# Cross-attention scores: heads in their own 64 rows of TensorE instead of pairs with zero blocks

## The chip, the cores and the metric

One Trainium2 chip with 8 cores. The program runs on all 8 at once, each with its own two of the 16 batches, and nothing is exchanged between them. The time is device microseconds of the slowest core.

## What is computed

The reference is one block of three layers on x (16 batches, 64 tokens, 256 channels). What matters here is the first, cross-attention to a context of 1601 rows with 192 channels:

```python
q = (layernorm(x) @ q_w + q_b)          # 16 heads of 16
kv = ctx @ kv_w + kv_b                  # 1601 keys and values
attn = softmax(q * hd ** -0.5 @ k.T)    # 16 heads, 64 x 1601
x = x + (attn @ v) @ proj_w + proj_b
```

Self-attention over the 64 tokens and a two-layer linear network with weights of its own on each core follow; they make up the tail, from about 88 us on.

## The kernel before

A core has B = 2 batches of N = 64 queries, H = 16 heads of HD = 16. Keys are computed in float32 and split into bfloat16 parts `k_hi` and `k_lo`, queries into `q_hi` and `q_lo`, with head and dimension on the partitions. Scores are the sum of three products (hi by hi, lo by hi, hi by lo). For that SP's queue copies keys to `k_flat`, seen as `k_stack`: for each of the 8 pairs of heads, 96 rows (hi, lo, hi of 32 rows each, L352) with the 1601 keys as columns. `q_stack` has the same 96 rows, and for each pair two blocks of 64 columns, one for each head, in which the rows of the other head are zero. They come out of a selection with the identity (`q_select`, L801) and a scaling by `row_scale` (L559 on ScalarE, L1055 on VectorE, four operations each).

The work of a batch goes in three steps.

- **Maxima** (`a_unit` L752, `a_max` L1064): a unit gives the scores of a pair, (head, query) on 128 partitions, against half of the keys, 800 or 801 columns in two matmuls. VectorE takes the maximum along the row. There are 16 units (`A_UNITS`).
- **Turn** (`max_split`, `max_turn` L761, `max_row` L564): the negated maxima are split in two bfloat16 parts, laid as columns 96 and 97 of `max_hl`, and turned by eight transposes into rows 96 and 97. ScalarE copies these two rows into `q_stack`. The same rows of `k_stack` hold ones. One memset and two transfers from ScalarE's queue fill them (L455, L608, L610), so the transposed product comes out with the maximum already subtracted.
- **Transposed scores and output** (`b_tile` L772, `exp` L574, `pv_tile` L789): for each of KT = 13 tiles of 128 keys, 8 matmuls over 98 rows give keys by (head, query), 1024 columns in two banks. ScalarE takes the exponential, and 32 float32 matmul instructions in four column blocks add the product with values and ones to `o_ps`.

The order on every engine is written out. `PHASE_X` puts the maxima of batch 0 among the last values of batch 0 and the keys and values of batch 1 (`KV_PER_A` says how many after each unit). `PHASE_YZ` then gives for each tile of batch 0 the transposed scores, the units of maxima of batch 1 (`A_PER_TILE`) and the output of the tile before, with the second turn ahead of the last tile, and after that the tiles of batch 1. Two buffers (S0, S1) take turns in X and three in what follows.

Around it: VectorE begins with a memset of `warm` and then waits for weights (L1090) and context (L1032). GpSimd splits the context of batch 1 (L439 to L445), then makes `vb_rows` (L472) and the fills behind it. SP's queue issues one transfer after the other, each in about 0.6 us. In batch 1, `stack_k(1, 0, j)` alternates with the four parts of `w1`, and `stack_k(1, 1, j)` follows (L383 to L389). GpSimd needs `w1` for its split in L501, which waits for VectorE's bias product (L1135).

Of the kernel before, what the change touches and what calls it, by code (L numbers as in the profile page):

```python
# [28 lines left out]
P = 128  # L29
# [19 lines left out]
STACK = 96  # L49
STACKM = STACK + 2  # L50
# [7 lines left out]
HALF_KEYS = [HALF, S - HALF]  # L58
# [32 lines left out]
KV_PER_A = [1, 1, 0, 1, 1, 1, 1, 1, 1, 0, 1, 1, 1, 1, 1, 1]  # L91
# [17 lines left out]
A_PER_TILE = [1, 1, 1, 1, 1, 1, 1, 2, 2, 2, 1, 0, 0]  # L109
# [18 lines left out]
def build(nc, x, ctx, wkv_k, wkv_v, wq, wkqvT, wp, wprojT, wproj, w1, w2T, small, rows, consts, out):  # L128
    with ExitStack() as st:
# [40 lines left out]
        k_flat = sb("k_flat", [STACKM, 2, PAIRS * S], BF16)  # L170
# [4 lines left out]
        q_stack = sb("q_stack", [STACKM, 2, PAIRS, 2, N], BF16)  # L175
        probs = sb("probs", [P, PROBS, H * N])
        max_part = sb("max_part", [P, PAIRS, 2])
        neg_max = sb("neg_max", [P, PAIRS])
        max_hl = sb("max_hl", [P, PAIRS, STACKM], BF16)
# [96 lines left out]
        ones_in = sem("ones_in")  # L276
# [11 lines left out]
        STEPS = ("identb norm0 rstd0 xn0 xT0_ps xT0 q_ps q_hi q_lo q_sel q_bank0 q_bank1 causal_b "  # L288
# [26 lines left out]
        def q_parts(bank, h, b):  # L315

            dst = q_stack[0:STACK, b, 4 * bank:4 * bank + 4, h, :]
            return dst, s_ps[0][0:STACK, 512 * bank:512 * bank + 512].rearrange("r (a b n) -> r b a n", a=4, b=B)[:, b]

# [7 lines left out]
        def _(sp):  # L327
# [40 lines left out]
            keys_ready(0, STACK_K[0])  # L368
            for j in range(PAIRS // 2):
# [33 lines left out]
        def _(pool):  # L403
# [49 lines left out]
            nc.gpsimd.memset(max_hl[:, :, :], 0.0).then_inc(fills, 1)  # L453
            pool.wait_ge(fills, 4)
            nc.gpsimd.memset(k_flat[STACK:STACKM, 0, 0:S], 1.0).then_inc(fills, 1)  # L455
            pool.wait_ge(fills, 5)
# [12 lines left out]
            pool.wait_ge(rest_done[1], CHUNKS)  # L469
            pool.wait_ge(small_in, 16)  # L470
# [50 lines left out]
        def _(act):  # L521
# [31 lines left out]
            def q_stacked():  # L553

                act.wait_ge(done["q_sel"], 1)
                for h in range(2):
                    for b in range(B):
                        dst, src = q_parts(0, h, b)
                        nc.scalar.activation(dst, src, ACT.Copy, scale=row_scale[0:STACK, h:h + 1]  # L559
                                             ).then_inc(done["q_bank0"], 1)  # L560

            def max_row(b):
                act.wait_ge(max_turned, b + 1)
                copy(q_stack[STACK:STACKM, b, :, :, :].rearrange("r a h n -> r (a h n)"),  # L564
                     m_bf[STACK:STACKM, :]).then_inc(max_rows, 1)

# [37 lines left out]
            act.wait_ge(const_in, 16)  # L604
            q_stacked()
            act.wait_ge(fills, FILLS)
            first_row = k_flat[STACK:STACKM, 0, 0:S].rearrange("r (a s) -> r a s", a=1)
# [745 lines left out]
```

## Time and profile before

| | us |
|---|---|
| median of the 2 runs shown (115.28, 117.6) | 116.44 |
| the profiled execution | 117.08 |
| its span, slowest core (core 0) | 115.3 |
| spans of cores 0 to 7 | 115.3, 112.6, 112.3, 113.7, 112.7, 111.3, 112.0, 112.6 |
| TensorE matmul, weight load | 99.1 (86%), 70.9 (61%) |
| VectorE, ScalarE, GpSimd | 76.2 (66%), 62.3 (54%), 42.1 (37%) |

TensorE has 1570 matmuls and as many weight loads. Weight loads overlap matmuls. A busy TensorE isn't one at its peak, since matmuls are pipelined and their ends modelled, so distances between starts say more than durations. The share of busy time is a mean over stages with different limits. An idle stretch marked "issue" is one in which the engine waited for nothing that the profile shows. Instructions reach each engine by DMA too; these packets have queues of their own in the DMA view, marked "instruction".

### The profile page before, as it was taken

How to read it: one execution, taken by the hardware profiler on the slowest of the kernel's cores; microseconds unless marked ns; L12 is line 12 of the kernel's file. 1: busy time of each engine (PE TensorE's matmuls, PEld its weight loads, DVE VectorE, ACT ScalarE, POOL GpSimd, SP SyncE). 2: the span in 40 equal slices, each digit the busy share in tenths (PEclk: the TensorE clock that was granted, in tenths of full speed). 3: DMA queues.
4: the chain of work that ended last, by engine and by line, in shares of the span. 5: the costliest groups of instructions: out<-in, count | busy, mean ns of one | idle time of the engine just before them, and what ended most of it. 6: DMA issues, size and time to landing. Idle time of an engine off the chain costs nothing.

```text
span 115.3 us, 3646 instructions; the slowest of 8 cores (111.3 to 115.3 us)
## 1 busy us (share of the span) xinstructions
PE 99.1 (86%) x1570; PEld 70.9 (61%) x1570; DVE 76.2 (66%) x128; ACT 62.3 (54%) x97; POOL 42.1 (37%) x48
## 2 busy tenths in 40 slices
PE   5856489989799899999949999899997999989860
PEld 2222247966366367765537577698886778858640
DVE  0202799179889999777616986099994319849651
ACT  4214956775344344477616637989997223666200
POOL 7484959888336000200005950004960006300010
PEclk9999999999999999999999999999999999999999
DMA  3899977996677789999985510000000000000001
GB/s 94 168 227 285 298 270 126 244 260 132 176 173 168 165 117 261 206 215 212 209 205 188 138 53 6 6 0 9 6 6 0 6 0 0 0 6 0 0 0 45
DMA packets 9474, 13.48 MB, mean 117 GB/s; under 512 B 1364, under 2 KB 7636, under 8 KB 9458
## 3 DMA queue, kind: packets, MB, share of 16 engines
q1 hardware_dynamic: 9424, 13.16, 48.2%
q8 instruction: 12, 0.20, 0.7%
q10 hardware_dynamic: 34, 0.10, 0.5%
q14 instruction: 4, 0.03, 0.1%
HBM read 8.10 MB, written 0.13 MB: 71 GB/s over the span
## 4 chain that ended last, share of the span: by engine, by line
PE 49%; DVE 17%; issue 16%; DMA 7%; ACT 6%; SPq 2%; POOL 1%; POOLq 0%; DVEq 0%
PE o_ps L789 10%; PE s_ps L772 10%; DVE max_part L1064 8%; DMA ctx_f<-ctx 7%; PE s_ps L752 6%; PE s_ps L736 6%; DVE k_lo L1040 4%; ACT probs L574 3%; PE o_ps L736 2%; PE m_ps L736 2%; PE o_ps L701 2%; ACT k_hi L535 2%; PE m_ps L701 1%; PE s_ps L701 1%; SPq L330 1%
## 5 line engine op out<-in xcount | busy, mean ns | idle before, releaser
L1064 DVE TENSOR_REDUCE max_part<-s_ps 128x1 f32<-128x800 f32 (+1 forms) x32 | 30.5, 985 | 7.0 <-PE s_ps L752 7.0
L574 ACT ACTIVATE probs<-s_ps 128x1024 f32<-128x1024 f32 (+1 forms) x26 | 25.7, 1027 | 9.5 <-PE s_ps L772 9.2
L789 PE MATMUL o_ps<-probs,v_ones 128*32 128x64 f32 (+1 forms) x832 | 16.5, 222 | 2.9 <-issue 2.4
L789 PEld LDWEIGHTS o_ps<-probs,v_ones 128*32 128x32 f32 (+1 forms) x832 | 12.8, 109 | 7.7 <-issue 6.0
L752 PE MATMUL s_ps<-k_flat,q_stack 96*128 96x512 bf16 x64 | 15.8, 335 | 1.7 <-DVE max_part L1064 1.5
L772 PE MATMUL s_ps<-q_stack,k_flat 98*128 98x128 bf16 (+1 forms) x208 | 15.1, 220 | 0.3 <-ACT q_stack L523 0.2
L772 PEld LDWEIGHTS s_ps<-q_stack,k_flat 98*128 98x128 bf16 (+1 forms) x208 | 11.8, 99 | 2.3 <-ACT q_stack L523 0.7
L701 PE MATMUL s_ps<-ctx_hl,wkv_hi 128*128 128x400 bf16 (+1 forms) x24 | 6.5, 333 | 2.9 <-DVE k_lo L1040 1.5
L752 PEld LDWEIGHTS s_ps<-k_flat,q_stack 96*128 96x128 bf16 x64 | 5.1, 98 | 5.6 <-issue 2.8
L736 PE MATMUL s_ps<-wkv_hi,ctx_hl 128*128 128x256 bf16 x42 | 7.7, 273 | 0.0
L407 POOL TENSOR_TENSOR rstd<-rstd,mhalf 128x1 f32<-128x1 f32 x3 | 2.2, 722 | 14.0 <-DVE rstd L1021 14.0
L523 ACT ACTIVATE v_ones<-s_ps 128x512 f32<-128x512 f32 x7 | 4.1, 598 | 4.9 <-PE s_ps L736 4.3
L494 POOL TENSOR_SCALAR k_lo<-w2T_sb 128x2048 bf16<-128x2048 f32 x1 | 1.9, 1901 | 12.8 <-DMA k_flat<-k_hi 12.8
L535 ACT ACTIVATE k_hi<-s_ps,small_sb 128x400 bf16<-128x400 f32 (+1 forms) x8 | 4.5, 592 | 3.2 <-PE s_ps L701 3.2
L1040 DVE SCALAR_TENSOR_TENSOR k_lo<-s_ps,small_sb,k_hi 128x400 bf16<-128x400 f32 (+1 forms) x8 | 4.9, 630 | 1.8 <-ACT k_hi L535 1.8
L501 POOL TENSOR_SCALAR w2T_sb<-ctx_f 128x2048 bf16<-128x2048 f32 x1 | 1.9, 1901 | 11.4 <-DVE k_hi L1135 11.4
L523 ACT ACTIVATE ctx_hl<-ctx_f 128x400 bf16<-128x400 f32 (+2 forms) x4 | 2.8, 704 | 5.4 <-DMA ctx_f<-ctx 5.4
L701 PEld LDWEIGHTS s_ps<-ctx_hl,wkv_hi 128*128 128x128 bf16 x24 | 2.1, 97 | 5.6 <-ACT ctx_hl L523 1.9
L736 PE MATMUL s_ps<-wkv_lo,ctx_hl 128*128 128x256 bf16 x28 | 5.3, 272 | 0.0
L851 PE MATMUL s_ps<-warm 128*128 128x512 bf16 x12 | 4.2, 521 | 1.2 <-DVE warm L1093 1.2
L420 POOL TENSOR_TENSOR ctx_hl<-ctx_f,ctx_hl 128x400 bf16<-128x400 f32 (+1 forms) x4 | 4.5, 1127 | 1.7 <-ACT ctx_hl L523 1.5
L488 POOL TENSOR_TENSOR xb<-x_sb,xb 128x256 f32<-128x256 f32 x1 | 0.7, 728 | 11.8 <-DVE xb L1124 11.8
(185 smaller groups left out, 200.8 us busy)
## 6 DMA issues: line engine op xcount, KB each, us to landing
ctx_f<-ctx SPq DMA_DIRECT2D x6, 400.0 KB, 6.5
k_flat<-k_hi SPq DMA_DIRECT2D x16, 100.1 KB, 3.6
k_flat<-k_hi SPq DMA_DIRECT2D x16, 100.0 KB, 5.3
w2T_sb<-w2T SPq DMA_DIRECT2D x4, 256.0 KB, 6.3
ctx_f<-w SPq DMA_DIRECT2D x4, 256.0 KB, 7.1
ctx_f<-ctx SPq DMA_DIRECT2D x2, 401.0 KB, 7.2
k_flat<-k_lo SPq DMA_DIRECT2D x8, 100.1 KB, 3.3
k_flat<-k_lo SPq DMA_DIRECT2D x8, 100.0 KB, 5.2
```

What stands on the lines that cost most here:

```text
L420: nc.gpsimd.tensor_tensor(ctx_hl[:, 0, 2, k0:k1], ctx_f[:, 0, k0:k1], ctx_hl[:, 0, 0, k0:k1], ALU.subtract).then_inc(lo_done[0], 1)
L523: return nc.scalar.activation(dst, src, ACT.Copy)
L535: nc.scalar.activation(k_hi[:, b, g, k0:k1], slot(("k", b, u))[2][:, 0:k1 - k0], ACT.Identity, bias=k_bias[:, g:g + 1]).then_inc(khi_done, 1)
L574: nc.scalar.activation(probs[0:rows, i % PROBS, :], bank[0:rows, :], ACT.Exp).then_inc(free[name], 1)
L701: mm = pe.matmul(bank[:, 0:k1 - k0], w[:, 0, wi, P * g:P * g + P], ctx_hl[:, b, at, k0:k1], start=start and m == 0, stop=stop and m == len ...
L736: mm = pe.matmul(bank[0:keys, C * j:C * j + C], ctx_hl[:, b, at, P * t:P * t + keys], w[:, 1, wi, :], start=(m == 0), stop=(m == len(TERMS ...
L752: mm = pe.matmul(bank[:, at:at + w], lhs, k_stack[0:STACK, b, pair, HALF * half + at:HALF * half + at + w], start=True, stop=True)
L772: mm = pe.matmul(bank[0:keys, P * pair:P * pair + P], k_stack[:, b, pair, P * t:P * t + keys], q_stack[:, b, pair, :, :].rearrange("r h n ...
L789: mm = pe.matmul(o_ps[32 * j:32 * j + 32, N * g:N * g + N], v_ones[0:keys, b, t, VW * h:VW * h + 32], probs[0:keys, i % PROBS, N * h:N * h ...
L851: pe.matmul(s_ps[0][:, 0:BANK_COLS], warm[:, 0:P], warm[:, :], start=True, stop=True)
L1040: V.scalar_tensor_tensor(out=k_lo[:, b, g, k0:k1], in0=bank[:, 0:k1 - k0], scalar=k_bias[:, g:g + 1], in1=k_hi[:, b, g, k0:k1], op0=ALU.ad ...
L1064: V.tensor_reduce(max_part[:, pair, half:half + 1], bank[:, 0:HALF_KEYS[half]], AX.X, ALU.max).then_inc(free[name], 1)
```

## The change

- Every head has its own 64 rows. Row 4d + 1, 2, 3 of a half hold hi, lo and hi of dimension d, row 4d holds ones. Of these only rows 0 and 32 of each half meet something that isn't zero, the two parts of the maxima. `k_flat` and `q_stack` have all 128 partitions, and `q_stack` has 64 columns for a pair instead of 128.
- A unit of maxima is a chunk of 400 or 401 keys for two pairs: four matmuls of 64 rows by 64 columns, each in its own quadrant. There are still 16 units, and VectorE reduces 2 x 400 elements to two. Units stand in twos in `PHASE_X` and `PHASE_YZ`.
- A transposed tile is 16 matmuls over 64 rows with 64 moving columns. The two halves write to different banks.
- Selection: a matrix `sel` (two copies from the identity by VectorE, zeros by GpSimd) and 32 matmuls instead of 24; the scaling is one operation on each of the two engines.
- The turn has four transposes. VectorE, not ScalarE, adds the result to `q_stack` in place.
- Ones: VectorE fills batch 0 in three memsets (3200, 2800, 6808 elements written as half as many words), GpSimd fills batch 1 in one, ahead of `vb_rows`. SP's queue waits for both. The two transfers of ScalarE's queue go.
- The parts of `w1` are loaded after all keys of batch 1, each when the one before has landed.

```diff
-A_UNITS = [(half, 4 * g + j) for half in range(2) for j in range(PAIRS // 2) for g in range(2)]
+A_UNITS = [(2 * half + i, j) for half in range(2) for j in range(PAIRS // 2) for i in range(2)]
-KV_PER_A = [1, 1, 0, 1, 1, 1, 1, 1, 1, 0, 1, 1, 1, 1, 1, 1]
+KV_PER_A = [0, 2, 0, 1, 0, 2, 0, 2, 0, 2, 0, 1, 0, 2, 0, 2]
-A_PER_TILE = [1, 1, 1, 1, 1, 1, 1, 2, 2, 2, 1, 0, 0]
+A_PER_TILE = [2, 0, 2, 0, 2, 0, 2, 0, 2, 2, 2, 0, 0]
...
-        k_flat = sb("k_flat", [STACKM, 2, PAIRS * S], BF16)
+        k_flat = sb("k_flat", [P, 2, PAIRS * S], BF16)
-        q_stack = sb("q_stack", [STACKM, 2, PAIRS, 2, N], BF16)
+        q_stack = sb("q_stack", [P, B, PAIRS, N], BF16)
+        sel = sb("sel", [P, 2, P, 4], BF16)
-        max_hl = sb("max_hl", [P, PAIRS, STACKM], BF16)
+        max_hl = sb("max_hl", [P, PAIRS // 2, 2, 2, 32], BF16)
...
             def stack_k(b, half, j):
-                    both = k_stack[32 * part:32 * part + 32, b, :, k0:k1].rearrange("r (g a) s -> r g a s", g=2)
+                    both = k_stack[part + 1:P:4, b, :, k0:k1].rearrange("r (g a) s -> r g a s", g=2)
...
+            sp.wait_ge(k_set[1], 1)
             for j in range(PAIRS // 2):
                 stack_k(1, 0, j)
-                part = slice(W12_TILES * j, W12_TILES * (j + 1))
-                sp.dma_start(w1_sb[:, part, :], w1[:, part, :]).then_inc(w1_in, 16)
             keys_ready(1, STACK_K[1])
             for j in range(PAIRS // 2):
                 stack_k(1, 1, j)
+            for j in range(W12_STEPS):
+                part = slice(W12_TILES * j, W12_TILES * (j + 1))
+                if j:
+                    sp.wait_ge(w1_in, 16 * j)
+                sp.dma_start(w1_sb[:, part, :], w1[:, part, :]).then_inc(w1_in, 16)
...
             pool.wait_ge(rest_done[1], CHUNKS)
+            nc.gpsimd.memset(k_flat[:, 1, :].bitcast(F32), K_ONES).then_inc(k_set[1], 1)
             pool.wait_ge(small_in, 16)
...
             def a_unit(b, u):
-                for at in range(0, HALF_KEYS[half], BANK_COLS):
-                    w = min(BANK_COLS, HALF_KEYS[half] - at)
-                    mm = pe.matmul(bank[:, at:at + w], lhs,
-                                   k_stack[0:STACK, b, pair, HALF * half + at:HALF * half + at + w],
-                                   start=True, stop=True)
+                for g in range(2):
+                    for par in range(2):
+                        half = slice(ROWS * par, ROWS * par + ROWS)
+                        mm = pe.matmul(bank[N * g:N * g + N, BANK_COLS * par:BANK_COLS * par + k1 - k0],
+                                       q_stack[half, b, 2 * j + g, :], k_stack[half, b, 4 * g + j, k0:k1],
+                                       start=True, stop=True)
...
             def max_turn(b):
-                for pair in range(PAIRS):
-                    mm = pe.transpose(m_bf[0:STACKM, P * pair:P * pair + P], max_hl[:, pair, :], identb[:, :])
+                for j in range(PAIRS // 2):
+                    mm = pe.transpose(m_bf[:, P * j:P * j + P],
+                                      max_hl[:, j, :, :, :].rearrange("p h x o -> p (h x o)"), identb[:, :])
...
             def b_tile(b, t):
-                for pair in range(PAIRS):
-                    mm = pe.matmul(bank[0:keys, P * pair:P * pair + P], k_stack[:, b, pair, P * t:P * t + keys],
-                                   q_stack[:, b, pair, :, :].rearrange("r h n -> r (h n)"), start=True, stop=True)
+                for x in range(PAIRS):
+                    j, g = divmod(x, 2)
+                    for par in range(2):
+                        half = slice(ROWS * par, ROWS * par + ROWS)
+                        at = BANK_COLS * par + N * x
+                        mm = pe.matmul(bank[0:keys, at:at + N], k_stack[half, b, 4 * g + j, P * t:P * t + keys],
+                                       q_stack[half, b, x, :], start=True, stop=True)
...
             def q_select():
-                    for part, q in enumerate((q_hi, q_hi, q_lo)):
-                        mm = pe.matmul(s_ps[0][32 * part:32 * part + 32, P * pair:P * pair + P],
-                                       identb[:, 32 * j:32 * j + 32], q[:, g, :], start=True, stop=True)
+                    for part, q in enumerate((q_hi, q_lo)):
+                        for par in range(2):
+                            at = HD * (2 * j + par)
+                            mm = pe.matmul(s_ps[0][ROWS * par:ROWS * par + ROWS, P * x:P * x + P],
+                                           sel[:, part, at:at + HD, :].rearrange("p d r -> p (d r)"), q[:, g, :],
+                                           start=(part == 0), stop=(part == 1), skip_group_check=True)
...
+            def max_row(b):
+
+                dve.wait_ge(max_turned, b + 1)
+                rows = q_stack[:, b, :, :].rearrange("p x n -> p (x n)")
+                V.tensor_tensor(rows, m_bf[:, 0:PAIRS * N], rows, ALU.add).then_inc(max_rows, 1)
...
+            ones_rows(0, 1600)
+            ones_rows(1600, 3000)
             wkv_low(0)
+            ones_rows(3000, PAIRS * S // 2)
             odd_low(1)
```

## Rows read from the trace of the kernel before

**Rows 1.** The page's first line.
```profile
span 115.3 us, 3646 instructions; the slowest of 8 cores (111.3 to 115.3 us)
```

**Rows 2.** Timeline of VectorE (start, duration, what), then chain (start, duration, what).
```profile
27.02 1.89 DVE L1064 TENSOR_REDUCE max_part<-s_ps 128x1 f32<-128x800 f32 x2 [0.19 <-PE s_ps L752]
...
44.86 0.62 DVE L1040 SCALAR_TENSOR_TENSOR k_lo<-s_ps,small_sb,k_hi 128x401 bf16<-128x401 f32 x1
45.41 1.88 DVE L1064 TENSOR_REDUCE max_part<-s_ps 128x1 f32<-128x801 f32 x2
...
31.56 1.09 PE s_ps L736 x10
...
33.00 0.86 PE o_ps L701 x5
```

**Rows 3.** Chain, one step of Y: start, duration, what.
```profile
61.27 0.55 PE s_ps L772 x8
61.82 0.34 PE s_ps L752 x2
62.16 0.58 PE o_ps L789 x32
```

**Rows 4.** Timeline of ScalarE in Z.
```profile
75.40 9.74 ACT L574 ACTIVATE probs<-s_ps 128x1024 f32<-128x1024 f32 x10 [0.39 <-PE s_ps L772]
```

**Rows 5.** Timeline of TensorE, core 0, at two issue waits.
```profile
59.23 0.55 PE L789 MATMUL o_ps<-probs,v_ones 128*32 128x64 f32 x25 [1.82 <-issue]
...
88.13 0.65 PE L789 MATMUL o_ps<-probs,v_ones 65*32 65x64 f32 x31 [0.55 <-issue]
```

**Rows 6.** Timeline of TensorE, core 1: start of Y, end of Z.
```profile
49.16 0.62 PE L772 MATMUL s_ps<-q_stack,k_flat 98*128 98x128 bf16 x8 [0.22 <-ACT q_stack L523]
...
83.13 1.42 PE L789 MATMUL o_ps<-probs,v_ones 128*32 128x64 f32 x65
85.38 0.65 PE L789 MATMUL o_ps<-probs,v_ones 65*32 65x64 f32 x31 [0.82 <-issue]
```

**Rows 7.** DMA, core 1, 40 slices: 70 to 90, then 82 to 86.
```profile
GB/s 0 0 33 0 0 0 0 0 0 33 0 0 0 0 0 16 0 33 0 0 0 0 0 0 0 33 0 0 0 0 0 0 0 33 0 0 0 0 0 0
...
q8 instruction: 5, 0.08, 2.0%
...
GB/s 0 0 0 0 0 0 0 0 164 0 0 0 0 0 0 0 0 0 0 0 0 0 0 0 0 0 0 0 0 0 0 0 0 0 0 0 0 0 0 0
```

**Rows 8.** Timeline of TensorE: matmuls in separate blocks.
```profile
76.19 1.10 PE L789 MATMUL o_ps<-probs,v_ones 128*32 128x64 f32 x64
...
101.73 0.69 PE L957 MATMUL s_ps<-k_lo 32*64 32x128 f32 x32
```

**Rows 9.** Timelines of ScalarE and VectorE: row copy, 128x512 addition.
```profile
49.33 1.02 ACT L523 ACTIVATE q_stack<-m_ps 2x1024 bf16<-2x1024 bf16 x1 [0.35 <-PE m_ps L761]
...
103.25 0.69 DVE L1232 TENSOR_TENSOR ctx_hl<-s_ps,row_max 128x512 f32<-128x512 f32 x1
```

**Rows 10.** Chain, and timeline of VectorE: selection of queries.
```profile
23.72 0.63 PE s_ps L801 x24
...
22.96 0.61 DVE L1046 SCALAR_TENSOR_TENSOR q_lo<-s_ps,small_sb,q_hi 128x128 bf16<-128x128 f32 x2 [2.37 <-ACT q_hi L550]
```

**Rows 11.** Timelines of VectorE, GpSimd, SP's queue around the fills.
```profile
0.85 0.27 DVE L1093 MEMSET warm<- 128x256 uint32 x1 [0.85 <-PEq L1347]
4.27 0.69 DVE L1090 TENSOR_TENSOR wkv_lo<-wkv_f,wkv_hi 128x512 bf16<-128x512 f32 x1 [3.15 <-ACT wkv_hi L523]
10.12 0.58 DVE L1032 TENSOR_TENSOR ctx_hl<-ctx_f,ctx_hl 64x400 bf16<-64x400 f32 x1 [5.16 <-ACT ctx_hl L523]
...
33.49 1.04 POOL L472 TENSOR_TENSOR vb_rows<-wp_sb,small_sb 128x512 f32<-128x512 f32 x1 [3.72 <-DMA wp_sb<-wp]
...
35.27 0.52 POOL L477 MEMSET v_diag<- 128x512 f32 x1
...
39.55 0.59 SPq L353 DMA_DIRECT2D k_flat<-k_hi  x1
```

More of the change, by code:

```diff
@@ L48 @@
 VROW = H * VW + HD - 1
-STACK = 96
-STACKM = STACK + 2
+ROWS = 64
+K_ONES = 1.0019378662109375
 PROBS = 3
@@ L275, in build @@
         odd_rest_done = sem("odd_rest_done")
-        ones_in = sem("ones_in")
+        k_set = [sem(f"k_set{b}") for b in range(2)]
         lo_done = [sem(f"lo_done{b}") for b in range(2)]
@@ L368, in _ @@
             keys_ready(0, STACK_K[0])
+            sp.wait_ge(k_set[0], 3)
             for j in range(PAIRS // 2):
@@ L555, in q_stacked @@
                 act.wait_ge(done["q_sel"], 1)
[L556 to L565, printed above, removed]
+                dst, src = q_parts(0)
+                nc.scalar.activation(dst, src, ACT.Copy, scale=SCALE).then_inc(done["q_bank0"], 1)
             def exp(b, t):
@@ L603, in _ @@
             v_unit(0, 3)
[L604 removed]
             q_stacked()
[L606 to L612 removed]
+            for what in KV_FIRST[4:] + PHASE_X + MAX_FILL:
                 if what[0] == "k":
@@ L616, in _ @@
                     v_unit(*what[1:])
-            max_row(0)
-            for what in MAX_FILL[1:]:
-                v_unit(*what[1:])
-            for t in range(KT - 1):
+            for t in range(KT):
                 exp(0, t)
-            max_row(1)
-            exp(0, KT - 1)
             for t in range(KT):
@@ L794, in q_select @@
             def q_select():
-                pe.wait_ge(done["identb"], 1)
+                pe.wait_ge(done["sel"], 2)
                 pe.wait_ge(done["q_lo"], 2)
-                for pair in range(PAIRS):
-                    g, j = divmod(pair, 4)
-                    for part, q in enumerate((q_hi, q_hi, q_lo)):
-                        mm = pe.matmul(s_ps[0][32 * part:32 * part + 32, P * pair:P * pair + P],
-                                       identb[:, 32 * j:32 * j + 32], q[:, g, :], start=True, stop=True)
+                for x in range(PAIRS):
+                    j, g = divmod(x, 2)
+                    for part, q in enumerate((q_hi, q_lo)):
[4 more added lines that the diff above has]
+                                           start=(part == 0), stop=(part == 1), skip_group_check=True)
                 mm.then_inc(done["q_sel"], 1)
@@ L1051, in q_stacked @@
                 dve.wait_ge(done["q_sel"], 1)
-                for h in range(2):
-                    for b in range(B):
-                        dst, src = q_parts(1, h, b)
-                        V.tensor_scalar(dst, src, row_scale[0:STACK, h:h + 1], None, ALU.mult
-                                        ).then_inc(done["q_bank1"], 1)
+                dst, src = q_parts(1)
+                V.tensor_scalar(dst, src, SCALE, None, ALU.mult).then_inc(done["q_bank1"], 1)
             def a_max(b, u):
-                half, pair = A_UNITS[u]
+                c, j = A_UNITS[u]
+                k0, k1 = CHUNK_AT[c]
                 name, n, bank = slot(("a", b, u))
@@ L1063, in a_max @@
                     dve.wait_ge(max_step, 1)
-                V.tensor_reduce(max_part[:, pair, half:half + 1], bank[:, 0:HALF_KEYS[half]], AX.X,
+                V.tensor_reduce(max_part[:, j, :, c], bank.rearrange("p (h k) -> p h k", h=2)[:, :, 0:k1 - k0], AX.X,
                                 ALU.max).then_inc(free[name], 1)
@@ L1127, in _ @@
             max_split(1)
+            max_row(1)
             o_out(0)
```

54 lines of the change are left out of this document (27 added, 27 removed).

## The prediction, made before the changed kernel had run

> **What bounds the kernel now.** I read the page's head, then the chain of TensorE's work step by step, then each other engine's timeline in the same stretches, then the DMA view for instruction packets. All times are of one execution: its slowest core spans 115.3 us and it took 117.08 us, so 1.78 us lie around the span; the median of the two runs shown is 116.44 [rows 1]. I split the kernel into X (maxima of batch 0 with the remaining keys and values, 27.0 to 47.3), a handover (to 50.4), Y (scores and outputs of batch 0 with maxima of batch 1, thirteen steps), Z (the same thirteen for batch 1, to 88.8) and a tail that the change leaves alone.
>
> In X, VectorE does 16 reductions of 0.90 each and 8 keys of 0.55, together 18.8 of 20.2 us [rows 2]; TensorE is as full beside it. In Y, TensorE is the bound: a step takes 1.47 us, of which the transposed tile has 0.55, the maxima unit 0.34, the output product 0.58 [rows 3]. VectorE needs 0.90 for each of its 16 units there and ScalarE 0.97 a step. In Z ten exponentials run back to back, 9.74 for 10 [rows 4]: ScalarE bounds it, not TensorE.
>
> The view that decides is a smaller one. On core 0 TensorE stands still for 1.82 us in the middle of an output product, with 25 of its 32 matmuls still to come, and nothing that the profile shows holds it [rows 5]. On core 1 it stands for 0.82 us after the first matmul of the last product (64 of two tiles and one more, then 31) [rows 6]; core 0 stands for 0.55 at the same instruction [rows 5]. Between the two places of core 0 lie, by the program, 698 matmuls of products, 168 of transposed scores, 18 of maxima and 8 transposes: 892, or with their weight loads 1784 instructions, which is 7 x 255. The DMA view of core 1 shows what comes in such portions: the "instruction" queue moves packets of 16 KB (0.08 MB in 5), and with the data queues empty they start about 1.0, 4.5, 8.5, 12.5 and 16.5 us into a stretch of 20 [rows 7]. The one before the stall starts at 82.8, and TensorE goes on at 85.38, 2.6 us later. So I read: TensorE's code arrives in portions of about 255 instructions, the next is asked for when the last one is entered, and one cycle of this takes 3.5 to 4.0 us. Z before asks for 80 instructions per 0.97 us, a portion in 3.1 us; it lives on what lay ready and stalls once it is used up. Y asks for 84 per 1.47, a portion in 4.5 us, and mostly doesn't feel it.
>
> The Trainium skill, page Runtime: NRT & Kernel Launch, section Instruction fetch mechanics, speaks of 16 KiB blocks too, but calls the cost of crossing one "mostly hidden" and gives TensorE room for 2048 instructions. By that rule nothing here would wait for code, and rival 1 below, 111.0, would be the forecast; the stall on core 1 with empty queues speaks against it.
>
> **The change part by part.** *Transposed tile*: 8 pairs of weight load and matmul over 98 rows become 16 pairs over 64 rows with 64 columns moving. Before, a pair takes 69 ns (8 in 0.55) [rows 3]. No row has 64 rows by 128 columns. Bounds: where matmuls lie in 8 separate blocks, 32 of them with 128 columns take 0.69 in all; products in four column blocks take 1.10 for 64 [rows 8], 14 to 17 ns a pair with the last one's length taken off. So 16 pairs take from 0.26 (16 ns each) to 1.1 (69 each, if the halves don't overlap). I take 0.30, by the blocked rows. *Maxima unit*: 4 matmuls of 400 columns in four separate quadrants instead of 800 columns through the whole array: 0.34 becomes 0.17 if they overlap as those rows do, 0.34 to 0.67 if only in part or not. VectorE reduces 800 elements as before. A step of Y thus needs 0.30 + 0.17 + 0.59 and some 0.1 for changes of shape: 1.16 instead of 1.47. Thirteen steps would save 4 us, Z at most 0.5 (ScalarE).
>
> *But the code grows.* From the first transposed tile to the last product TensorE now has 26 x (16 + 64) + 14 x 4 + 16 = 2152 instructions. After: 26 x (32 + 64) + 14 x 8 + 8 = 2616. Ahead of it 80 are added (64 in maxima of batch 0, 16 in the selection, 8 in the two early units, less 8 in the turn). Core 0's long stall lies 306 instructions into Y (80 of tiles, 20 of maxima, 192 + 14 of products), so edges lay at 306 and 51. Moved up by 80, they lie 29 before Y and 226 into it, the last of nine more at 2521. Cost: the edge at 226 is reached 3.0 us into Y; nine portions follow, six with quiet queues at 3.75 (mean of 3.5 to 4.0), three while the data queues are full, for which I take 4.2. There the bounds are 3.5 and 5.5, the latter being 3.7 and the 1.8 of core 0's stall. Sum 3.0 + 22.5 + 12.6 + 0.8 for the last 95 instructions = 38.9 us. On core 1 Y and Z now take 36.9 (49.16 to 86.03 [rows 6]). So **+2.0 us** on an undisturbed core, although TensorE's array has less to do.
>
> *X*: units come in pairs now, two maxima, then two keys or values. Walking it (a pair 0.45 on TensorE, key 0.86, value 1.09 [rows 2]; then reductions of 0.90, and for a key ScalarE's copy, about as long as VectorE's 0.6, before VectorE's) the last reduction ends 20.2 us after the first maxima unit starts: VectorE waits in each portion for the key that now comes late. Gain 0; bounds -1.4 (VectorE never idle) and +0.8.
>
> *Handover*: before, the turn ends at 49.3, ScalarE copies the two rows for 1.02 and the first tile starts at 50.40 [rows 9]. After, four transposes instead of eight (-0.2) and VectorE adds 128x512 in place; nearest row 0.69 [rows 9]. **-0.6**. Behind it on VectorE the first maxima of batch 1 wait 0.8 longer; Y has room, 14.4 of reductions in 20.
>
> *Selection of queries*: 24 matmuls in 0.63 [rows 10] become 32 in two column blocks, 0.85: **+0.2** on TensorE's way to X. The two copies into the selector have 256 and 128 elements, where 512 take 0.69 [rows 11]; they fall into VectorE's idle 2.37 [rows 10]. The scaling becomes one operation on each engine; it hides behind values.
>
> *Ones*: VectorE sets 128x256 words in 0.27 [rows 11], so the three pieces take 1.7, 1.5 and 3.6. The first two lie in its idle 3.15, the third in the idle 5.16. Uncovered, a piece would push the first keys by up to 2 us. GpSimd's 6404 words at 1.02 ns (512 in 0.52) take 6.5, from 29.8 to 36.3; the transfers of batch 1 behind them are issued at 39.55 [rows 11]. Cover 3.2 us. SP's loads of w1 move behind them and run one by one, which ends late in Y at 4 us each; GpSimd reads w1 in Z, once VectorE has summed the bias product. Zero.
>
> **Sum.** Core 1: 112.6 + 2.0 - 0.6 + 0.2 = 114.2. The slowest core lies 2.7 above core 1, 1.8 of it from one late portion under load. As w1 no longer loads in between, I leave 1.5 of the 2.7: 115.7. With 1.78 around it **117.5 us**, 0.9% above the median.
>
> The Trainium skill, page TensorEngine Tiling (Array Packing), section Key Properties, says that a change of tiling mode drains TensorE. Y now has three shapes in turn instead of two. The 0.1 us per step above is my allowance; a loss of that size disappears behind the wait for code.
>
> **Rivals.**
> 1. *Code is no limit*, the stalls are chance: Y saves 4.0 at 1.16 per step, core 0's stall of 1.8 may stay, Z 0.5, handover 0.6, -5.1 together and -6.1 with 1.0 of the stall: 111.0. For it: three quarters of the portions of Y arrive unnoticed. Against: cores 0 and 1 stall at the same instruction, right behind the stretch that asks fastest. Chance 0.18.
> 2. *Weight loads don't overlap between the halves* (other side): a tile of 16 x 69 ns = 1.1 makes the step of Y 1.96 and of Z 1.7, against 1.47 and 1.1 now: +6.4 and +7.8, about 130. It decides from a tile of 0.7 on, where the array needs more time than code supply takes (101 instructions a step, 1.5 us). Against: the blocked rows. Chance 0.07.
> 3. *Code late under load*: three portions at 5.5 instead of 4.2: +3.9, 121. For it: core 0's stall. Against: w1 is out of the way. Chance 0.12.
> 4. *The forecast*, 115.3 to 120: chance 0.63.
>
> **Numbers.** About 2% (2.3 us) is what a measurement of this kernel can tell. Faster by more: rival 1 and a little of the forecast, 0.20. Slower: rivals 2 and 3 and the forecast's upper end, 0.33. Within: 0.47. The range 112.5 to 121 leaves out most of rival 1 and rival 2. The forecast's own range is 115.3 to 120, from the bounds of X, handover and loaded portions.
>
> **What will show it.** Right: a tile of about 0.3 us by its own duration, while Y and Z together stay above 37 us; "issue" waits of TensorE summing to several us, at places 255 instructions apart; instruction packets 3.5 to 4 us apart right through Y and Z; ScalarE with gaps in Z, where it has none now. Rival 1: no more issue waits than now, Z with exponentials back to back, Y near 16 us. Rival 2: tiles of 1 us. X wrong: the last reduction of batch 0 more than 1 us away from 47.3.

## The result, and the profile after

The changed kernel takes 121.69 us (median; 121.05 to 122.17 in 11 runs) where the kernel before takes 116.93 in the runs beside it (115.28 to 118.31, 10 runs). The ratio is 1.046 with a 95% interval of 1.041 to 1.052: 4.6% slower. In some executions of every version the cores of one die show a lower granted clock and take longer; the ratios, and all times of the experiments below, leave these out, while the two medians above hold them. The prediction was 117.5 with a range of 112.5 to 121.0, so the time lies 4.2 us above the one and 0.7 above the end of the other.

The page of the kernel after, first line, the clock row of its second part, the instruction queue, and the groups that answer to [rows 1, 3, 4]:

```profile
span 120.0 us, 4200 instructions; the slowest of 8 cores (116.9 to 120.0 us)
...
PEclk9999999999999999999999996579999999999999
...
q8 instruction: 14, 0.23, 0.9%
...
L570 ACT ACTIVATE probs<-s_ps 128x1024 f32<-128x1024 f32 (+1 forms) x26 | 25.6, 1023 | 14.5 <-PE s_ps L760 12.1
L778 PE MATMUL o_ps<-probs,v_ones 128*32 128x64 f32 (+1 forms) x832 | 18.5, 235 | 4.7 <-issue 4.7
L760 PE MATMUL s_ps<-q_stack,k_flat 64*128 64x64 bf16 (+1 forms) x416 | 11.2, 199 | 3.4 <-issue 3.3
```

Two groups of matmuls now wait 8 us together for "issue", with nothing that the profile shows to hold them, and the clock row has a dip that the forecast did not know of. The chain of work through Y and Z, core 0 (start, duration, what), shows both:

```profile
57.34 0.58 PE o_ps L778 x32
58.09 0.40 issue
58.49 0.35 PE s_ps L760 x12
...
61.00 0.34 PE s_ps L760 x16
...
61.68 0.81 issue
...
63.72 1.90 DVE max_part L1054 x2
...
66.63 1.02 issue
...
72.06 1.21 issue
...
75.14 1.01 PE o_ps L778 x32
...
83.85 1.11 issue
84.96 0.31 PE o_ps L778 x6
85.27 0.57 PE s_ps L760 x32
85.85 1.03 PE o_ps L778 x64
86.88 0.49 PE s_ps L760 x26
87.36 1.33 issue
88.69 0.26 PE s_ps L760 x6
...
91.15 1.26 issue
92.42 0.98 PE o_ps L778 x54
```

What to see. A transposed tile takes 0.34 us where it took 0.55 [rows 3]. Between the waits at 83.85 and 87.36 TensorE runs 6 + 32 + 64 + 26 = 128 matmuls, that is 256 instructions with their weight loads, and from one resumption to the next pass 88.69 - 84.96 = 3.73 us, then 92.42 - 88.69 = 3.73. The nine places where it stands so from 58 us on, the edges of the portions, lie 256 instructions apart, within one, if the few semaphore instructions in TensorE's queue are counted too, and the stalls of the other cores lie at the same places. Counted from TensorE's first instruction, the stalls of the kernel before lie on the same grid: its two on core 0 [rows 5] at instructions 956 and 2749, the nine of the change at 1212 to 3261. So the place depends on the count alone, not on what the instruction does. The products at 75.14 take 1.01 where the same 32 take 0.58 at 57.34: that is the dip, TensorE's clock at its lower level, 1.2 GHz.

ScalarE in Z, which ran ten exponentials back to back before [rows 4], has gaps now:

```profile
79.29 1.99 ACT L570 ACTIVATE probs<-s_ps 128x1024 f32<-128x1024 f32 x2 [0.62 <-PE o_ps L778]
81.94 2.85 ACT L570 ACTIVATE probs<-s_ps 128x1024 f32<-128x1024 f32 x3 [0.65 <-PE o_ps L778]
```

X and the handover on VectorE, core 0, which answer to [rows 2, 9, 11] (the selector's second copy, the first reduction of batch 0, the key that waits longest, the last reduction, the new addition, the first reduction of batch 1):

```profile
20.35 0.98 DVE L1120 CAST sel<-const_sb 128x128 bf16<-128x128 f32 x1
...
27.09 1.89 DVE L1054 TENSOR_REDUCE max_part<-s_ps 128x2 f32<-128x800 f32 x2 [1.38 <-PE s_ps L736]
...
35.04 0.63 DVE L1032 SCALAR_TENSOR_TENSOR k_lo<-o_ps,small_sb,k_hi 128x400 bf16<-128x400 f32 x1 [0.89 <-ACT k_hi L539]
...
46.42 1.88 DVE L1054 TENSOR_REDUCE max_part<-s_ps 128x2 f32<-128x800 f32 x2
...
50.15 0.42 DVE L1079 TENSOR_TENSOR q_stack<-m_ps,q_stack 128x512 bf16<-128x512 bf16 x1 [0.64 <-PE m_ps L745]
50.49 0.98 DVE L1054 TENSOR_REDUCE max_part<-s_ps 128x2 f32<-128x800 f32 x1
```

X starts where it did (27.09 against 27.02 [rows 2]) and its last reduction ends at 48.30 against 47.29: 0.9 us longer, with VectorE waiting for ScalarE's copies of keys. From there to the first exponential pass 3.2 us (51.45 by ScalarE's timeline), 0.6 less than before (51.06 - 47.29 = 3.8). TensorE's first transposed tile starts 2.7 us behind the last reduction (51.00) where it was 3.1 (50.40). The last product ends at 93.40 where it ended at 88.78 [rows 5]; the tail behind it is 26.6 us against 26.5.

### The profile page after: what moved, and what is told of

It is laid out like the page before. It is cut to its first block, busy times and chain, and to the rows that moved or that the text cites. A ratio compares the mean times of both kernels' runs of the same rounds, so it can differ in the third digit from the quotient of the medians.

```text
span 120.0 us, 4200 instructions; the slowest of 8 cores (116.9 to 120.0 us)
## 1 busy us (share of the span) xinstructions
PE 95.8 (80%) x1842; PEld 67.4 (56%) x1842; DVE 82.4 (69%) x132; ACT 59.4 (49%) x92; POOL 46.7 (39%) x49
## 4 chain that ended last, share of the span: by engine, by line
PE 46%; issue 20%; DVE 19%; DMA 6%; ACT 3%; SPq 2%; POOL 1%; POOLq 0%; DVEq 0%
PE o_ps L778 12%; DVE max_part L1054 11%; PE s_ps L760 7%; DMA ctx_f<-ctx 6%; PE s_ps L720 6%; PE s_ps L736 5%; DVE k_lo L1032 4%; PE o_ps L720 2%; PE s_ps L685 2%; PE o_ps L685 2%; ACT k_hi L539 2%; PE m_ps L685 1%; DVE ctx_hl L1024 1%; SPq L330 1%; PE s_ps L906 1%
## 5 line engine op out<-in xcount | busy, mean ns | idle before, releaser
L1054 DVE TENSOR_REDUCE max_part<-s_ps 128x2 f32<-128x800 f32 (+1 forms) x32 | 29.9, 984 | 6.5 <-PE s_ps L736 6.5
L778 PE MATMUL o_ps<-probs,v_ones 128*32 128x64 f32 (+1 forms) x832 | 18.5, 235 | 4.7 <-issue 4.7
L778 PEld LDWEIGHTS o_ps<-probs,v_ones 128*32 128x32 f32 (+1 forms) x832 | 14.6, 118 | 7.6 <-issue 6.8
L760 PE MATMUL s_ps<-q_stack,k_flat 64*128 64x64 bf16 (+1 forms) x416 | 11.2, 199 | 3.4 <-issue 3.3
L736 PE MATMUL s_ps<-k_flat,q_stack 64*64 64x400 bf16 (+1 forms) x128 | 10.2, 346 | 4.4 <-DVE max_part L1054 4.2
L760 PEld LDWEIGHTS s_ps<-q_stack,k_flat 64*128 64x128 bf16 (+1 forms) x416 | 8.3, 101 | 6.2 <-issue 4.5
L736 PEld LDWEIGHTS s_ps<-k_flat,q_stack 64*64 64x64 bf16 x128 | 3.7, 103 | 9.3 <-issue 8.8
L1083 DVE COPY o_sb<-o_ps 128x256 f32<-128x256 f32 x2 | 0.8, 424 | 8.7 <-PE o_ps L778 8.7
L1093 DVE MEMSET k_flat<- 128x1600 f32 (+2 forms) x3 | 5.5, 1837 | 1.2 <-issue 1.2
L473 POOL MEMSET k_flat<- 128x6404 f32 x1 | 5.4, 5434 | 0.1
```

The costliest lines, as they stand in the source:

```text
L473: nc.gpsimd.memset(k_flat[:, 1, :].bitcast(F32), K_ONES).then_inc(k_set[1], 1)
L736: mm = pe.matmul(bank[N * g:N * g + N, BANK_COLS * par:BANK_COLS * par + k1 - k0], q_stack[half, b, 2 * j + g, :], k_stack[half, b, 4 * g ...
L760: mm = pe.matmul(bank[0:keys, at:at + N], k_stack[half, b, 4 * g + j, P * t:P * t + keys], q_stack[half, b, x, :], start=True, stop=True)
L778: mm = pe.matmul(o_ps[32 * j:32 * j + 32, N * g:N * g + N], v_ones[0:keys, b, t, VW * h:VW * h + 32], probs[0:keys, i % PROBS, at:at + N], ...
L1054: V.tensor_reduce(max_part[:, j, :, c], bank.rearrange("p (h k) -> p h k", h=2)[:, :, 0:k1 - k0], AX.X, ALU.max).then_inc(free[name], 1)
L1093: V.memset(k_flat[:, 0, :].bitcast(F32)[:, i0:i1], K_ONES).then_inc(k_set[0], 1)
```

## The experiments

Theories. CODE: the portions of TensorE's instructions set the length of Y and Z, and the 464 that the change adds there are its loss. ARRAY: the matmuls themselves cost more than the chain shows (halves that hinder each other, changes of shape). For the part that the forecast had too small, LOAD: a portion comes late while w1 and the weights behind it are loaded; TENSORE or ORDER: it comes late because TensorE stands on reductions that come in twos. The twelve runs were made in three groups of four, each group on another chip beside the kernel before, whose median was 115.98, 117.53 and 115.45 us there. Ratios stand against it; a difference in us between groups is less sure than one within a group.

**Half the product instructions, in both kernels.** Eight matmuls of 128 columns in place of sixteen of 64, so the array has the same to do. Each stationary block then also meets another head's probabilities and half of the heads' values are left out. The second kernel is the one before with the same edit.

```
-                for h in range(H):
+                for h in range(H // 2):
-                    mm = pe.matmul(o_ps[.., N * g:N * g + N], .., probs[0:keys, i % PROBS, at:at + N], ..
+                    mm = pe.matmul(o_ps[.., 2 * N * g:2 * N * g + 2 * N], .., probs[.., 2 * N * h:2 * N * h + 2 * N], ..
```

> The kernel after, with each output product of two heads as one matmul of 128 moving columns under the first head's values: 8 products a tile instead of 16. It leaves out half of the value blocks, so its output isn't the reference's; the columns that pass through the array are the same, its instructions are fewer by 32 a tile (1784 from the first transposed tile to the last product, instead of 2616). Theory CODE (TensorE's instructions arrive too slowly): the demand falls to 64 instructions a step, a portion in 4 us, so the issue waits in the second batch go, exponentials run back to back there, and the time falls by 6 to 9 us, to 113 to 115.5. Rival ARRAY (changes of tile shape and the lowered clock cost the time): 120.5 to 122.5, as the array has as much to do.

> The same edit in the kernel before (1320 instructions instead of 2152 in the two batches' tiles; output not the reference's, half of the value blocks left out). CODE: before lost only its few issue waits (0.8 us at the end of each core's second batch, 1.8 on one core), so 115 to 116.3. ARRAY: unchanged, 116.9. Both: the difference between this and the same edit of the kernel after is what the change does when code is no limit; CODE says after is then the faster one, by 1 to 4 us.

The change takes 112.61 us with this edit, ratio 0.967 (0.956 to 0.977), the kernel before 115.27, ratio 0.989 (0.975 to 1.002). A product still takes 0.57 a tile by the chain of the first:

```profile
57.85 0.57 PE o_ps L777 x16
58.43 0.34 PE s_ps L760 x16
```

So 416 matmuls less, which are 832 instructions with their weight loads, with the array's time unchanged, turn a loss of 4.6% into a gain of 3.3%; the kernel before gains about 1%, within its interval. Between the two lie 2.7 us in favour of the change. CODE stands; ARRAY expected over 120.

**More instructions in the kernel before.** Four float32 matmuls of one column behind the products of each tile, in the trace eight matmuls and eight weight loads. They start the sum of their four blocks anew, which disturbs the output, and have one column each for the array.

```
+                for j in range(4):
+                    mm = pe.matmul(o_ps[32 * j:32 * j + 32, 4 * N:4 * N + 1], v_ones[.., VW * j:VW * j + 32],
+                                   probs[0:keys, i % PROBS, 0:1], start=True, stop=True, skip_group_check=True)
```

> The kernel before with four more matmuls of a single moving column behind each tile's products, written to unused columns: 16 instructions a tile, as many as the change adds, and hardly any work. CODE: 416 instructions are 1.6 portions of 3.75 us, less what Y has to spare: 119.5 to 121.5, with issue waits of several us on every core and instruction packets 3.5 to 4 us apart through the second batch. ARRAY: 16 instructions at 8 ns are 0.13 us a tile, felt in the first batch only: 118 to 118.8, and no more issue waits than before.

119.66 us, ratio 1.028 (1.011 to 1.045). The 208 matmuls and 208 loads, 416 instructions, cost some 3 us by themselves, within a wide interval; the time is just inside CODE's bounds (119.5 to 121.5), and ARRAY had 118 to 118.8. The chain's issue waits of 1 us and more lie there at two places, one in Y and one in Z:

```profile
55.33 2.08 issue
...
85.62 1.23 issue
```

**The transposed tile alone undone.** Eight matmuls over all 128 rows against zero blocks again, in the changed kernel. The queries are scaled and completed in two pieces on each engine; all else is as in the change.

```
-                    for par in range(2):
-                        half = slice(ROWS * par, ROWS * par + ROWS)
-                        mm = pe.matmul(bank[0:keys, at:at + N], k_stack[half, ..], q_stack[half, b, x, :], ..
+                    mm = pe.matmul(bank[0:keys, P * x:P * x + P], k_stack[:, b, ..],
+                                   q_stack[:, b, x, :, :].rearrange("r h n -> r (h n)"), ..
```

> The kernel after with only the transposed tile undone: queries in blocks with zeros again, 8 matmuls over 128 rows and 128 columns; maxima in quadrants, order, turn and fills as after. 16 instructions a tile fewer (2200). CODE: the loss goes: 115.5 to 117.5, although a tile takes the array 0.5 instead of 0.34 us. ARRAY: a shape less in the first batch but 0.2 us more per tile: 119 to 121. If the order in twos or VectorE's added work were the cause: above 120.

117.97 us, ratio 1.011 (0.994 to 1.028): between the two expectations, 3.7 us below the change. So this part, which makes the array's work 26 x (0.55 - 0.34) = 5.5 us shorter and adds 416 instructions, makes the kernel some 3.7 us longer. ARRAY is refuted in sign. The rest of 1% was left to the order in twos, which the next run takes away.

**The order of X and Y undone**, once on top of the last kernel, once on the change itself (the lists of the kernel before for how many keys, values and maxima follow one another).

```
-KV_PER_A = [0, 2, 0, 1, 0, 2, 0, 2, 0, 2, 0, 1, 0, 2, 0, 2]
+KV_PER_A = [1, 1, 0, 1, 1, 1, 1, 1, 1, 0, 1, 1, 1, 1, 1, 1]
-A_PER_TILE = [2, 0, 2, 0, 2, 0, 2, 0, 2, 2, 2, 0, 0]
+A_PER_TILE = [1, 1, 1, 1, 1, 1, 1, 2, 2, 2, 1, 0, 0]
```

> The kernel of the run before (transposed tile over all 128 rows with its zero blocks, maxima in four tiles) but with the order of X and Y of the kernel before: reductions singly, one group of keys or values at a time. It tells where that run's remaining 1% to the kernel before came from. ORDER (reductions in twos leave TensorE and VectorE waiting on each other in X and Y): the page shows that X ended 1.0 us later after the change (48.3 against 47.3), so undoing the order gives about 1 us: 116.5 to 117.5 where that run had 118.45, that is level with the kernel before. SHAPES (matmuls of half and whole height next to each other cost TensorE about 0.1 us at each change, whatever the order): the single order has twice as many changes of shape, so no gain or a loss: 118.3 to 120.5.

> The change as it is, with the order of X and Y of the kernel before alone (reductions singly). CODE (the time is set by how fast TensorE's instructions arrive, and these are as many as in the change): gains at most the 1 us of X, since the portions of Y and Z are loaded at the same pace behind it: 120.5 to 121.7. ORDER (TensorE's stops on VectorE in Y, which come in pairs after the change, are what made the portions of late Y take 5.2 and 5.7 us): both go back to about 4 us, 2.8 us together, and X gives 1: 117.5 to 119.

119.28 us, ratio 1.014 (1.002 to 1.026), and 121.46, ratio 1.033 (1.015 to 1.051). The first is no gain over its neighbour, against ORDER; its last 1% stays unexplained. In the second X is 0.5 us shorter than in the change: by VectorE's timeline of core 0 its reductions run from 27.72 to 48.43, 20.7 us against 21.2. The median moves by 0.2 only, on a chip where the kernel before was slower; by the ratio, 1.033 against 1.046, the order may be worth up to 1.5 us, but the two intervals overlap. ORDER's 117.5 to 119 isn't reached.

**The late loads held back**, behind the last transposed tile of batch 0.

```
+            sp.wait_ge(b_done, KT)
             for j in range(W12_STEPS):
```

> The change as it is, with the loads of w1 and of the later weights held back until all transposed tiles of the first sequence are issued, so that they don't run during late Y. LOAD (the portions of instructions that came after 5.2 and 5.7 us in late Y were held up by those loads): both portions go back to about 4 us, 2 to 2.8 us less: 119 to 120, with the two cycles between TensorE's resumes in late Y under 4.5 us, if nothing in the tail waits for the weights. TENSORE (they were late because TensorE itself stood still on VectorE's reductions while the portion was due): the cycles stay at 5 us and more, 121.2 to 122.2, or longer if the tail now waits for weights.

125.75 us, ratio 1.068 (1.052 to 1.084). The total is slower than either theory gave. The table below tells a part of it, 1.8 us: long portions moved with the loads, into Z. Timeline of SP's queue, then the chain of work, both on core 6:

```profile
70.88 10.25 SPq L395 DMA_DIRECT2D ctx_f<-w  x4
81.18 1.35 SPq L396 DMA_DIRECT2D wprojT_sb<-wprojT  x1
82.57 5.77 SPq L403 DMA_DIRECT2D wkqv_sb<-wkqvT  x3
```

```profile
82.16 1.39 issue
83.54 0.31 PE o_ps L779 x6
83.86 0.57 PE s_ps L761 x32
84.43 1.03 PE o_ps L779 x64
85.46 0.49 PE s_ps L761 x26
85.95 3.25 issue
89.19 0.34 PE s_ps L761 x6
```

At 85.95 TensorE has nothing else to wait for: no reductions are left in Z. Nor is it the clock: core 6 is at the upper level from 78 to 88 us, and core 1 of this run, at the upper level until 89 us, takes 4.85 and 5.93 us for portions 5 and 7.

**The late loads taken out** (four columns of each of w1, wprojT and wkqv, every wait kept). The rest of wprojT and wkqv is set to zero by GpSimd at about 38 us, ahead of Y, and the result of the layers behind is left out.

```
-                sp.dma_start(w1_sb[:, part, :], w1[:, part, :]).then_inc(w1_in, 16)
+                sp.dma_start(w1_sb[:, part, 0:4], w1[:, part, 0:4]).then_inc(w1_in, 16)
```

> The change with the late loads (w1, wprojT and wkqv, about 2 MB, which run during late Y and early Z) cut to four columns each, so that the transfers are gone but every wait on them stays; the result of the layers behind them is left out. LOAD (a portion of instructions comes late while these transfers run: in the run that held them back, the portions of Z took 5 and 5.8 us in place of 3.8, as those of late Y had in the change): all portions take 3.5 to 4.2 us, and if TensorE stands still less there the granted clock may stay at its upper level: 117 to 119.5. TENSORE (the portions of late Y are late because TensorE itself is blocked by VectorE's reductions when it reaches the edge): nothing changes, 121 to 122.2, with the two cycles of late Y still over 5 us. This is VectorE's 1.9 us waits times two, which stay in any case.

119.77 us, ratio 1.029 (1.016 to 1.043): 1.9 us below the change, just above LOAD's range. For these runs I took from the trace of each core when TensorE starts again behind each edge; the table has the mean over the eight cores of the time from one to the next, in us, portions 1 to 8 after the first edge that is felt (58 us).

```
portion               1     2     3     4     5     6     7     8
the change          3.88  4.67  5.37  4.10  3.89  3.56  3.76  3.66
order singly        4.24  4.00  3.99  4.79  4.37  3.64  3.52  3.61
loads held back     3.67  4.19  4.38  3.74  5.05  3.83  5.17  4.62
loads taken out     3.66  4.67  4.51  3.53  4.02  3.66  3.69  3.69
```

Portion 3 goes from 5.37 to 4.38 and 4.51 without the loads beside it, and portions 5, 7 and 8 rise to 4.6 to 5.2 when the loads run there. That is LOAD. But portion 2 keeps 4.67 with no loads at all, and both are 4.0 in the order singly although the loads run: TensorE's standing still on two reductions has a share in it too. Then portions 4 and 5 are late instead, and the eight together are only 0.7 us shorter (32.2 against 32.9); without the loads they are 1.5 shorter (31.4). So a portion can be late by 1 us from either, and how the two divide it in late Y isn't settled.

**More for the array, hardly more instructions.** One matmul of 128x128 by 512 columns ahead of each transposed tile.

```
+                pe.matmul(bank[:, 0:BANK_COLS], warm[:, 0:P], warm[:, :], start=True, stop=True)
```

> The change with one more matmul ahead of each of the 26 transposed tiles: 128x128 by 512 columns of zeros into the tile's own bank, 52 instructions and 26 x 0.22 = 5.7 us of TensorE's array. It tells apart whether the array or the arrival of instructions sets the time of Y and Z, and whether the stretch at half clock matters. CODE: the array has that room, so only the 52 instructions count, a fifth of a portion, 0.8 us: 121.5 to 123; and if the granted clock fell because TensorE stood still, there is less of it and the time may be 1 to 2 us below that. ARRAY (TensorE's work is what Y and Z take, as in the kernel before): 125.5 to 128.

122.61 us, ratio 1.043 (1.024 to 1.061): in CODE's range (121.5 to 123), 0.9 us above the change, where ARRAY had 125.5 to 128. The profiled execution is a longer one (125.18 us), and its windows by core, 73 to 84 us, show what the clock does when the array is full (columns: stretch, its length, busy time and count of TensorE's matmuls and weight loads, VectorE, ScalarE, GpSimd, then the granted clock, the DMA share and GB/s), first core 1, then core 2:

```profile
73.00:84.00 11.00, 9.81 (x219) 6.41 (x220) 5.16 (x11) 5.12 (x5) 0.86 (x1) 0.53 0.21 57
...
73.00:84.00 11.00, 9.63 (x376) 6.73 (x372) 9.73 (x13) 8.20 (x9) 5.38 (x2) 1.00 0.16 51
```

Core 2 keeps the upper clock, spans 117.9 us and has no issue wait over 0.7 us: the 26 matmuls, 0.32 us each in its chain, cost it 1 us against core 3 of the change, which kept its clock too (116.9). Core 1 works at the lower level for nearly all of the 11 us, does 219 matmuls where core 2 does 376, and spans 123.4. Where the clock holds, the array has the room that CODE says.

**Two heads in one product, result kept.** 8 matmuls of 64 output rows by 128 columns a tile; the blocks across heads are left unread. 416 matmuls less (832 instructions with their loads), in the change, in the kernel before, and in the change with the whole tile.

```
+                for p in range(PAIRS):
+                    mm = pe.matmul(o_ps[ROWS * q:ROWS * q + ROWS, P * g:P * g + P],
+                                   v_ones[0:keys, b, t, 2 * VW * p:2 * VW * p + ROWS], both[:, :, at:at + N], ..
```

> The change with the products of two heads in one instruction: 8 matmuls of 64 output rows by 128 columns a key tile in place of 16 of 32 rows by 64, of which the two blocks across heads are not used; the sum of the products is copied out whole (512 columns in place of 256), and turned by 8 matmuls of 34 columns. The reference's result is kept, unlike in the run with half the products. 416 instructions fewer in Y and Z. CODE (portions of instructions set the time): the same gain as in that run, less about 0.5 us for the larger copy and turn: 112.5 to 115.5, below both kernels. SUBSTITUTE (that run gained because its products also did less on the array): matmuls of 64 rows by 128 columns leave half of the array's columns for a second one, 8 x 128 columns in two at a time are 0.21 us a tile and don't come up: then still under 116, so a time above 117 would speak against CODE.

> The kernel before with the same products of two heads in one instruction (416 instructions fewer in Y and Z). It tells whether the change itself is worth something when the instructions are no limit in either kernel. CODE: the kernel before waited 2.4 us for instructions in all, and its Y and Z are bound by TensorE's array and ScalarE otherwise, so it gains 1 to 2.5 us, less 0.5 for the copy and turn, and the change with the same edit lies 1.5 to 3.5 us below it: 115 to 117.5. If both come out level, the change is worth nothing even without the limit of instructions.

> The products of two heads in one instruction with the transposed tile over all 128 rows and its zero blocks (8 matmuls of 128 columns, as before the change) and the maxima in four tiles: the fewest instructions of all in Z. CODE with instructions no limit any more: TensorE's array decides, 0.55 us a tile in place of 0.34, 13 of them in Y where TensorE is the bound, up to 2.7 us more than the change with these products, less what that one still waits for instructions (up to 1.5 us in Z): 113 to 116.5.

120.58 us, ratio 1.037 (1.022 to 1.051); 125.39, ratio 1.077 (1.057 to 1.097); 126.01, ratio 1.085 (1.064 to 1.106). All three are above what I expected, and a time above 117 for the first was to speak against CODE. It doesn't, since my price for the new product was wrong: chain of the change with it, then of the whole tile with it.

```profile
53.27 1.02 PE o_ps L779 x16
54.30 0.34 PE s_ps L760 x16
```

```profile
55.15 0.55 PE s_ps L762 x8
55.70 0.47 PE s_ps L741 x8
56.16 1.02 PE o_ps L780 x16
```

It takes 1.02 us and not 0.58: half of what the array computes is thrown away. But in the first of these kernels no issue wait over 0.14 us is left in Y and Z on the chain, so here the array is the bound, and then the change does what it is for. Against the kernel before with the same product it is 4.8 us faster, against the whole tile 5.4, and 26 tiles by 0.21 us are 5.5. No version with the reference's result came out below the kernel before.

## Why the prediction was wrong

The forecast's mechanism held and its sizes didn't. By its own steps, core 0 of the changed kernel, where the parts of the sum give 50.40 - 0.6 + 0.2 + 38.9 + 26.5 = 115.4 us of span:

- *Transposed tile 0.30*: 0.34. *Maxima unit 0.17*: two units take 0.59 in the chain (56.76), one 0.32, so the quadrants overlap only in part. It is no slower than the 0.34 before. The Trainium skill, page TensorEngine Tiling (Array Packing), section Key Properties, says that a change of tiling mode drains TensorE; values behind maxima took 1.20 here instead of 1.09, which agrees.
- *Portions of about 255 instructions*: 256, semaphore instructions counted; with them the stretch of 1784 between core 0's two stalls before has 1793, or 7 x 256 and one. *Quiet portions 3.75*: five of them on core 0 took 4.00, 3.75, 3.45, 3.73, 3.73, together 18.7 where the sum had 18.75. Right.
- *Three loaded portions at 4.2*: **the step that failed, and the largest miss.** They took 5.15, 5.62 and 4.48 on core 0, 15.25 against 12.6: **+2.65**. It is in the main rival 3's mechanism, with 5.1 each on core 0 where that rival said 5.5: on the mean of the eight cores the same three portions took 14.1 us, and 12.7 without the loads (the table, portions 2 to 4). The rest of core 0's lateness isn't explained, and the reductions in twos have a share in portion 2. The rival's argument against, that w1 was out of the way, was false; I had placed the loads "late in Y" and not asked which portions that meets. SP's queue, core 0, has the four loads of w1 and the weights behind them up to 72.09, beside portions 1 to 3:

```profile
55.44 10.62 SPq L394 DMA_DIRECT2D ctx_f<-w  x4
66.09 0.55 SPq L395 DMA_DIRECT2D wprojT_sb<-wprojT  x1
66.69 5.40 SPq L402 DMA_DIRECT2D wkqv_sb<-wkqvT  x3
```

- *From the first tile to the first portion's end 6.75*: 58.49 - 51.00 = 7.5, **+0.75**. The edge lay at 226 instructions into Y as counted, but was reached after 3.98 us on every core, not 3.0, mostly because TensorE first waits twice for VectorE's reductions, 0.21 and 0.53 us; the portion behind it took 3.5 on core 0. The step of 1.16 us took the array's work alone. The second of these waits, by TensorE's timeline:

```profile
52.52 0.36 PE L736 MATMUL s_ps<-k_flat,q_stack 64*64 64x400 bf16 x4 [0.53 <-DVE max_part L1054]
```

- *X 0, bounds -1.4 and +0.8*: **+0.9**, outside the bounds and just short of the 1 us that I named as the mark of a wrong step. Keys wait for ScalarE's copies by 0.41, 0.89, 0.34 and 0.21. Undoing the order alone gave back 0.5 of it; the rest stays unexplained.
- *Selection 0.85, +0.2*: 1.08 (32 matmuls of the chain from 23.37), 0.45 above the 0.63 before. It didn't reach X, which starts 0.07 later than before.
- *Handover -0.6*: -0.4 up to the first transposed tile, and -0.6 up to the first exponential, as the tile is shorter too. The addition took 0.42 where I had taken 0.69.
- *Ones, zero*: the three pieces took 1.39, 1.23 and 2.90 and GpSimd's 5.43, all below their prices, hidden as said. *Selector*: 0.30 and 0.98; the second costs more than the 0.69 I had given as its roof, and VectorE's idle time there took it.
- *Sum for the slowest core*: what the steps above miss is 0.9 + 0.75 + 2.65 and some 0.3 in the tail and the last portion: 4.6 on 115.4, which is the 120.0 measured (selection and handover miss 0.1 and 0.2 and cancel). The 1.5 us that I set aside for late portions of one core were too few, since every one of the eight cores had a portion of 4.8 us or more.

The granted clock was in no step. On core 0 it is 0.99 in Y and 0.84 in Z:

```profile
50.50:73.10 22.60, 16.74 (x621) 11.72 (x619) 15.92 (x21) 12.34 (x13) 5.98 (x2) 0.99 0.51 122
73.10:93.40 20.30, 15.59 (x693) 13.41 (x694) 12.23 (x15) 15.10 (x16) 6.04 (x2) 0.84 0.06 17
```

Ahead of the slow products TensorE had stood 1.02, 0.94 and 1.21 us between 66.6 and 73.3, for code and for VectorE. From the end of portion 3 to the last edge core 0 needs 19.2 us and core 1, with 0.63 in 73 to 84, 19.7, while cores 2 and 3, at the upper level from 73 us on, need 18.2 each. So the fall costs the change at most 1 to 1.5 us on such cores. No run isolates it: without the loads core 0 needs 19.0 for the same stretch at the upper level. In the profiled execution with the filler core 1, which fell, spans 4.6 us more than the median of the five cores that kept the upper level (123.4 against 118.8); what of that is the clock isn't shown.

The rivals: *Code is no limit* is refuted by the first pair of runs: with 832 instructions less the change takes 112.6, and that rival had 111.0 for the change as it is. *Weight loads don't overlap* is refuted by the tile's 0.34. The Trainium skill, page Runtime: NRT & Kernel Launch, section Instruction fetch mechanics, gives 16 KiB blocks, and q8's 14 packets of 0.23 MB agree; "mostly hidden" does not hold for matmuls as short as these, with nine waits of 0.3 to 1.3 us on core 0.

In short: the change takes 5.5 us off the array, of which Z, bound by ScalarE, had little use, and adds 464 instructions, at 3.75 us for 256; both stages then run at the pace at which instructions arrive.

## What to carry to other kernels

Count instructions as well as columns: splitting matmuls pays only while TensorE asks for fewer than 256 instructions (128 pairs of weight load and matmul) in about 3.75 us, which is 29 ns a pair. Look for issue waits at equal distances in the chain before cutting a matmul in two, and see which bulk loads run beside the portions, since such a portion came 0.9 to 1.4 us later here on the mean of the cores. A smaller tile is then worth its array time only where instructions fall elsewhere or the array is the limit again, as the first pair of runs and those with two heads in a product show.

## What the runs showed of the hardware that I had not expected

- Sixteen pairs of 64x128 weights with 64 columns, in two row halves, take 0.34 us, 21 ns a pair, against 69 ns for a pair over all rows with 128 columns.
- A fetch of instructions is delayed by ordinary loads of the same core: portions 5, 7 and 8, in Z with no reductions to wait for, took 4.6 to 5.2 us once 2 MB of loads ran there, against 3.7 to 3.9.
- Float32 matmuls of 64 output rows by 128 columns take 64 ns each in a row of 16 (1.02 us), those of 32 output rows by 128 columns 36 (0.57), and 32 rows by 64 columns 18 (0.58 for 32). So twice the output rows cost nearly twice the time here: joining two heads whose cross blocks go unread saves instructions and costs the array 0.44 us a tile.
- The clock fell to its lower level on seven of the eight cores of the change, for 3 to 10 us from 67 to 73 us on, behind stands of TensorE of about 1 us each. In Y and Z of the kernel before it fell on none, and without the late loads on three. What makes it fall isn't shown.
